# Blockwise inversion by columns, and filter copies on two engines from chunk 9 on

## The edit

The inversion goes by columns: once row j is final, its product with column j of the block is added to all later rows at once (an outer product for each block, in two parts of two blocks). Product and sum then have 2 x (j + 1) x (31 - j) elements a partition. The chunks that both engines copy become 0, 1 and 9 to 15: of an odd chunk ScalarE makes 4 copies and VectorE 8, of an even one 8 and 4. VectorE's copies stand behind the inversion in its program.

```diff
--- before.py
+++ after.py
@@ -310,7 +310,7 @@
         nd = sb("neg_decay_blocks", [128, NC, CB, CB])
         gsum = nd[0:80, :, :, :].rearrange("p c i j -> p (c i j)").rearrange("p (g n) -> p g n", n=GH)
         inv = sb("inverses", [128, NC, CB, CB])
-        prod = arena(M, 0, 3 * 1024)
+        prod = arena(M, 0, 1024)
         toep = arena(M, 3 * 1024, 2, TC, (NFIR + 1) * QUART)
         window = sb("window", [128, 2, NQ, FC, B])
         psum = ctx.enter_context(nc.psum_tensor("proj_psum", [128, 8, BLK], fp32))
@@ -368,7 +368,7 @@
 
             return 2 * ((PAIRS * n + TURN[p]) % 2) + m
 
-        SHARED_CHUNKS = {0, 1, NFC - 2, NFC - 1}
+        SHARED_CHUNKS = {0, 1, *range(NFC // 2 + 1, NFC)}
 
         def load_toep(eng, n):
 
@@ -835,31 +835,25 @@
             scale_grams(1)(last)
             keep_pieces(1)
 
-            def solution_rows(i, part):
-
-                half = CB // 2
-                if i <= half:
-                    blocks, first, last_k = slice(2 * part, 2 * part + 2), 0, i
-                else:
-                    blocks, first, last_k = slice(0, NC), half * part, (half, i)[part]
-                count = (blocks.stop - blocks.start, last_k - first, i - first)
-                at = part * NC * half * CB
-                p = prod[:, at:at + count[0] * count[1] * count[2]].rearrange("p (c k j) -> p c k j", c=count[0], k=count[1])
-                return p, inv[:, blocks, first:last_k, first:i], wide(nd[:, blocks, i, first:i], [128, *count], 2), inv[:, blocks, first:last_k, i]
+            def spread(j, part):
+
+                blocks, solved, later = slice(2 * part, 2 * part + 2), slice(0, j + 1), slice(j + 1, CB)
+                shape = [128, 2, j + 1, CB - 1 - j]
+                at = part * NC // 2 * CB * CB // 4
+                p = prod[:, at:at + math.prod(shape[1:])].rearrange("p (c k i) -> p c k i", c=2, k=j + 1)
+                return p, wide(inv[:, blocks, solved, j], shape, 3), wide(nd[:, blocks, later, j], shape, 2), inv[:, blocks, solved, later]
 
             dve.wait_ge(nd_in, 32)
-            for i in range(1, CB):
+            for j in range(CB - 1):
                 for part in range(2):
-                    if i == CB // 2 + 1:
-                        dve.wait_ge(inv_row[1 - part], i - 1)
-                    if i > 1:
-                        dve.wait_ge(inv_row[part], i - 1)
-                    p, solved, decays_of_row, row = solution_rows(i, part)
-                    dve.tensor_tensor(p, solved, decays_of_row, ALU.mult).then_inc(inv_mul[part], 1)
+                    p, column, decays_on, rest = spread(j, part)
+                    if j > 0:
+                        dve.wait_ge(inv_row[part], j)
+                    dve.tensor_tensor(p, column, decays_on, ALU.mult).then_inc(inv_mul[part], 1)
                 for part in range(2):
-                    p, solved, decays_of_row, row = solution_rows(i, part)
-                    dve.wait_ge(inv_mul[part], i)
-                    dve.tensor_reduce(row, p, AX.X, ALU.add).then_inc(inv_row[part], 1)
+                    p, column, decays_on, rest = spread(j, part)
+                    dve.wait_ge(inv_mul[part], j + 1)
+                    dve.tensor_tensor(rest, rest, p, ALU.add).then_inc(inv_row[part], 1)
 
             for n in range(2, NFC):
                 keep_pieces(n)
```

## The computation

```python
attn = jnp.where(strict, -(kb @ sw(k)), 0.0)
T = jnp.linalg.inv(jnp.eye(chunk, dtype=q.dtype) - attn)    # chunk = 32, 4 blocks for each of 32 x 4 sequences and heads
...
paths = jnp.stack([_dwconv(v, fir_s).reshape(b, Ln, H, DV), _dwconv(v, fir_m).reshape(b, Ln, H, DV),
                   _dwconv(v, fir_l).reshape(b, Ln, H, DV), delta_path, v.reshape(b, Ln, H, DV)], axis=3)
```

## Where the time went without the edit

| what | value |
|---|---|
| time, median of 3 runs | 1524.9 us (1518.93 to 1525.69) |
| the profiled execution, its own time taken as its span | 1522.6 us |
| TensorE busy | 1312.2 us (86%) |
| VectorE busy | 957.0 us (63%) |
| ScalarE busy | 677.6 us (44%) |
| copies by ScalarE (L719) | 168, mean 588 ns |
| filter matmuls (L600) | 512, busy 76.6 us, idle before 47.8 us, mostly for ScalarE's copies |
| 217 to 247 us: PE, VectorE, ScalarE busy | 17.98, 29.97, 28.04 us |
| 269 to 313 us: the same | 27.93, 32.76, 42.25 us |
| granted TensorE clock in these two stretches | 0.94, 0.88 of full |

### Its profile

How to read it: one execution, slowest core, us unless ns; L and a number is a source line. 1 busy time by engine, 2 the same in 40 slices (tenths; PEclk the granted TensorE clock), 3 DMA queues, 4 the chain that set the end, 5 groups by cost and what they waited for, 6 DMA issues and landing times. The chain is left out here.

```text
span 1522.6 us, 25188 instructions
## 1 busy us (share of the span) xinstructions
PE 1312.2 (86%) x8380; PEld 984.0 (65%) x8381; DVE 957.0 (63%) x1703; ACT 677.6 (44%) x1237; POOL 543.6 (36%) x461
## 2 busy tenths in 40 slices
PE   3889656659999999759999999879999999999895
PEld 1344456658888888638777778756666666666553
DVE  4899759759999999726766666746422112221296
ACT  2555339947777777623334433321022222222214
POOL 2566500014555555623222333202244444444211
PEclk9999778879999999969999999979999999999998
DMA  3599686653333333212233221140111111111254
GB/s 92 152 238 249 197 238 183 191 156 98 98 93 94 96 96 96 84 35 73 74 101 101 82 63 62 61 138 29 38 54 57 55 59 55 55 55 58 76 185 138
DMA packets 147328, 158.24 MB, mean 104 GB/s; under 512 B 63441, under 2 KB 112177, under 8 KB 145713
## 3 DMA queue, kind: packets, MB, share of 16 engines
q1 hardware_dynamic: 134320, 123.63, 27.6%
q0 software_dynamic: 8320, 29.37, 7.5%
q10 hardware_dynamic: 4608, 4.20, 0.8%
HBM read 104.72 MB, written 42.99 MB: 97 GB/s over the span
## 5 line engine op out<-in xcount | busy, mean ns | idle before, releaser
L2625 DVE TENSOR_TENSOR hidden<-unit_psum,gate 128x352 f32<-128x352 f32 x72 | 37.8, 525 | 205.7 <-ACT gate L2588 205.7
L2018 POOL TENSOR_TENSOR scores<-scores,score_max 128x1024 f32<-128x1024 f32 x32 | 60.7, 1898 | 190.5 <-DVE score_max L1947 190.5
L2556 PE MATMUL unit_psum<-wd,hiddenT 128*128 (+1 forms) x432 | 111.9, 395 | 14.0 <-issue 13.3
L529 PE MATMUL proj_psum<-filtered 128*128 128x512 f32 x192 | 92.7, 629 | 34.5 <-DMA filtered<-in_xT 27.9
L600 PE MATMUL proj_psum<-window,arena 128*128 128x128 f32 x512 | 76.6, 320 | 47.8 <-ACT filtered L719 28.8
L1872 ACT ACTIVATE scoresT<-mix_attend_psum 128x512 f32<-128x512 f32 x64 | 38.1, 598 | 176.1 <-PE mix_attend_psum L1766 176.1
L2414 POOL DMA_INDIRECT arena<-x_rows,token_of_slot x72 | 70.1, 973 | 122.2 <-PE unit_psum L2530 105.4
L719 ACT ACTIVATE filtered<-proj_psum 32x512 f32<-32x512 f32 x168 | 98.7, 588 | 30.8 <-PE proj_psum L600 26.7
L2494 POOL DMA_INDIRECT outs<-unit_out,choice_of_slot x72 | 71.3, 990 | 98.8 <-DVE unit_out L2630 95.0
L600 PEld LDWEIGHTS proj_psum<-window,arena 128*128 128x128 f32 x512 | 73.8, 233 | 50.6 <-issue 49.3
L748 DVE SCALAR_TENSOR_TENSOR filtered<-proj_psum,conv_taps,filtered 128x508 f32<-128x508 f32 (+1 forms) x144 | 95.0, 733 | 15.4 <-ACT filtered L647 15.4
(11 more groups left out here) (286 smaller groups left out, 3200.9 us busy)
## 6 DMA issues: line engine op xcount, KB each, us to landing
arena<-in_fir SPq DMA_DIRECT2D x32, 384.0 KB, 3.8
neg_decay_blocks<-in_gw1s POOLq DMA_DIRECT2D x8, 1280.0 KB, 10.6
ndg<-filtered SPq DMA_DIRECT2D x8, 1024.0 KB, 6.0
arena<-ndg SPq DMA_DIRECT2D x16, 512.0 KB, 3.8
arena<-in_ctxT SPq DMA_DIRECT2D x16, 512.0 KB, 3.6
arena<-outs SPq DMA_DIRECT2D x32, 256.0 KB, 3.0
window<-value SPq DMA_DIRECT2D x32, 192.0 KB, 3.8
filtered<-in_xT SPq DMA_DIRECT2D x8, 512.0 KB, 6.9
```

The costliest lines, as they stand in the source:

```text
L529: mm = pe.matmul(psum[:, pair_bank(n, p, m % 2), :], wqkv[m // KD][:, k, (m % KD) * 128:(m % KD) * 128 + 128], xT[:, u, k, :], start=(k == ...
L2018: pool.tensor_tensor(sc[:, i % 2, t, :, :], sc[:, i % 2, t, :, :], wide(mx[:, t, :], [128, XH, L], 2), ALU.subtract).then_inc(shifted[t], 1)
L2556: mm = pe.matmul(psum[:, u, DOWN, 0:D], hidT[0:HR[t], u, t, :], M.wd[0:HR[t], bass.ds(chosen["down"], 1), t, :].rearrange("p e n -> p (e n)"),
```

## Expected

ScalarE's copies bound the filter stage before, filter loads from chunk 11 on. Saving 2.6 us over three steps to chunk 14 and perhaps another 1.6, 3 to 4 us in all, gave 1521.3 us, range 1514 to 1527.

## Timing with the edit

Run time went up by 1.0%.

The changed kernel took 1541.11 us (median of 4 runs, 1537.47 to 1544.04) against 1525.3 us for the kernel before (median of 4 runs, one more than in the table ahead): the ratio is 1.0103, with a 95% interval of 1.0076 to 1.0129. It is slower, by about 16 us.

A forecast was written before the change was run, and what follows sets the result against it.

The forecast's parts named there:

- That ScalarE sets the pace before and the shorter inversion by itself shortens nothing: Filter stage before: ScalarE's 12 PSUM copies, 7.34 us a chunk, set the pace; the inversion is off the path.
- That the inversion loses a third of its elements: VectorE's inversion: products go from 33,984 to 21,824 a partition, sums likewise, in 124 instructions as before.
- That an element still costs 1.09 ns, so that the inversion takes about 53 us: VectorE's inversion: 0.04 us an instruction and 1.09 ns an element give about 53 us, ending near 270 us.
- That chunk 11, which needs the half of PSUM that chunk 9 leaves, waits for VectorE's copies of chunk 9 and starts no earlier than before, at about 276.5 us: Filter chunks: VectorE's 8 copies (5.7 us) empty chunk 9 at about 276.5 us; chunk 11 starts no earlier than 276.64.
- That filter loads then limit a chunk to 6.5 us: From chunk 11: matmuls 1.9 us, issue, 3.7 us landing; 6.5 us a chunk for 7.34, saving 2.6 us to chunk 14.
- The further 1.6 us that shorter gaps might spare in the matmuls of chunk 14: TensorE, chunk 14: shorter gaps may bring its slow matmuls from 5.44 us to 3.8, sparing another 1.6 us.
- That the rest of the stage moves up, for 3 to 4 us in all: Filter stage after chunk 14: the rest moves up unchanged, 3 to 4 us saved in all.
- The way to end slower: Inversion products at a 32-element stride run at half rate: about 77 us, chunk 9 waits, about 1545 us; slower 0.05.

## Review

### Why the prediction was wrong

The main cause: of the 16 filter chunks, those from chunk 9 on are copied out of PSUM by VectorE too, VectorE makes these copies only after the inversion, and the inversion took 69.3 us and not the 53 us forecast, because its products read a column of the decay block with elements 32 apart. TensorE stood still for 18.65 us, and the kernel took 1541.11 us, not 1521.3. With the product reading a row of the block, elements side by side, and all else as changed (which inverts another matrix), the inversion took 54.4 us, that wait shrank to 2.95 us, and the kernel took 1527.68 us (1.0004 of before, 0.9976 to 1.0032).

- *That ScalarE sets the pace before and the shorter inversion by itself shortens nothing:* right. With the inversion by columns alone, and the old sharing, the kernel took 1525.17 us (1.0004 of before, 0.9983 to 1.0025), though the inversion ended about 10 us sooner after its start.
- *That the inversion loses a third of its elements:* right as a count, from 33,984 products a partition to 21,824, and sums likewise.
- *That an element still costs 1.09 ns, so that the inversion takes about 53 us:* this is the step that failed. The price came from products of the kernel before, which read runs of neighbouring elements; it was about right for the sums (two of 512 elements in 1.31 us) and for products that read a row (1.30 us), and wrong for those that read the column (2.01 us). The inversions with and without that stride, 69.3 and 54.4 us, differ by 14.9 us, and the medians of the two kernels by 13.4 us, most of the 15.8 us lost. The split into 0.04 us an instruction and 1.09 ns an element was only rough (it adds up to 79.1 us for the old inversion, which took 79.8 us), but that is not what failed: with products that read a row the inversion came out 1.4 us over the forecast. The broadcast of the solved column, the other new thing in the product, is not to blame: without it, two products still took 1.96 us.
- *That chunk 11, which needs the half of PSUM that chunk 9 leaves, waits for VectorE's copies of chunk 9 and starts no earlier than before, at about 276.5 us:* right as a dependency, and therefore the place where the error came in: 294.04 us measured, 6.6 us after the inversion's end. With the row read it was 277.54 us.
- *That filter loads then limit a chunk to 6.5 us:* right in kind, roughly right in size. Between chunks 11 and 14 a chunk took 6.9 us in the changed kernel ((314.83 - 294.04) / 3), 6.2 us with the row read, against 7.3 us before. It gives back 1.3 us of the loss. The step from chunk 11 to 12 took 7.36 us, against 5.75 us with the row read: after standing still for 18.65 us, TensorE took 5.74 us for the matmuls of chunk 11, at a granted clock of 0.66 of full (294 to 300 us, a mean between its levels of 1.2 and 2.4 GHz), where they took 3.81 us at 1.00 (2.4 GHz) before and with the row read. The further 1.6 us that shorter gaps might spare in the matmuls of chunk 14 did not come: they took 5.44 us again. That the rest of the stage moves up, for 3 to 4 us in all, was borne out only with the row read, where the next stage began 3.0 us sooner than before; the whole runs did not show it.
- *The way to end slower:* the prediction named the stride, at half rate, for 77 us of inversion and 1545 us in all. The mechanism was the right one; the products took 1.55 times, not twice, their time (2.01 against 1.30 us for two), and the time came to 1541. Ending slower was given a chance of 5%, though the trace before holds a price for such a read.

That price stands in a later stage, among the groups of VectorE's instructions of the kernel before (busy us in all and mean ns of one stand behind the first bar):

```profile
L1969 DVE TENSOR_TENSOR residual<-mix_attend_psum,value 128x512 f32<-128x512 f32 x16 | 16.7, 1043 | 15.1 <-PE mix_attend_psum L1804 15.1
...
L1455 DVE TENSOR_TENSOR residual<-mix_attend_psum,x_tiles 128x512 f32<-128x512 f32 x16 | 10.9, 681 | 12.1 <-PE mix_attend_psum L1223 12.1
```

Both are sums of 512 elements with one operand in PSUM. The first reads the other from `value`, whose neighbouring channels lie 32 elements apart, and takes 1043 ns; the second reads `x_tiles`, elements side by side, and takes 681 ns. The difference is 0.71 ns an element. An estimate from these rows, 0.71 ns for each of the 21,824 products on top of the 53 us, gives about 68.4 us for the inversion; 69.3 us was measured.

The sharing needs its early start to be harmless: with the inversion by rows, which ended later still, the sharing alone took 1550.56 us (1.0141 of before, 1.0094 to 1.0187), with TensorE waiting 30.46 us.

### What to carry to other kernels

An instruction's price per element holds for the access pattern it was measured with. Where a rewrite turns a run of neighbouring elements into a column, look for a row in the trace that reads at the same stride and take its price, or store that operand turned. And before handing part of a critical loop to an engine with a long job ahead of it in program order, ask when that job ends and what a delay costs: here each microsecond of a late inversion became about one microsecond of the kernel's time, while in the old division an inversion 10 us shorter brought nothing.

### What the hardware showed that was not expected

The stride is not paid by every strided read. The first and the last columns of the inversion have products of the same size but another shape. Near its start, two products of 3 rows of 29 elements in each block (174 a partition) took 0.83 us with the column and 0.59 us with the row. The last columns of the inversion have short rows: two products of 28 rows of 4 elements in each block (224 a partition) took 1.07 us with the column and 0.72 us with the row, but two with 29 rows of 3 elements (174) took 0.64 and 0.61 us. With the column, all of these read their elements 32 apart, over and over for each row; the extra time appears at four such elements and is gone at three. What keeps three of them cheap was not tested.

The Trainium skill, page "SBUF — State Buffer", section "Door 1: The DMA port swizzle", says that SBUF has lines of 16 bytes and that each access that crosses to a new line pays a penalty, so that a stride of up to 4 fp32 is free. A stride of 32 elements crosses a line at each element; the 2.01 us against 1.30 us agree with a penalty, and the products with three elements a row show that it is not paid by each such access.
